# Rows of A turned later, and w0's third block ahead of a0's parts, in a two-layer LoRA kernel

**Profiler page.** The page is one execution under the profiler, slowest core; times in us unless marked ns, Lnnn a source line. Parts: engine busy times, 40 slices in busy tenths (PEclk is TensorE's granted clock), DMA queues, the critical chain, the costliest instruction groups (busy, mean ns, idle before and its releaser), DMA issues.

```text
span 88.7 us, 1974 instructions; the slowest of 8 cores (87.9 to 88.7 us)
## 1 busy us (share of the span) xinstructions
PE 77.5 (87%) x619; PEld 76.3 (86%) x619; DVE 51.8 (58%) x109; ACT 44.6 (50%) x101; POOL 6.7 (8%) x16
## 2 busy tenths in 40 slices
PE   0007999959999999799999999999999999999970
PEld 0006899959999999699999999999999999999960
DVE  2022555476995395899999919868292421625330
ACT  0633624387890575768977728274470503433140
POOL 0098600000400000000000000000000000000000
DMA  0779999999529789999999920000000000000014
GB/s 1 159 203 285 218 336 288 296 303 369 211 74 337 201 269 302 362 305 315 296 349 343 368 107 4 0 0 7 0 4 0 0 0 0 0 7 0 0 68 168
DMA packets 7513, 14.54 MB, mean 164 GB/s; under 512 B 976, under 2 KB 2000, under 8 KB 7376
## 3 DMA queue, kind: packets, MB, share of 16 engines
q1 hardware_dynamic: 6192, 10.36, 36.7%
q0 software_dynamic: 736, 3.47, 12.5%
q10 hardware_dynamic: 576, 0.59, 2.9%
HBM read 13.90 MB, written 0.52 MB: 163 GB/s over the span
## 4 chain that ended last, share of the span: by engine, by line
PE 56%; DMA 28%; POOL 5%; issue 4%; POOLq 1%; DVE 1%; ACT 1%; SPq 0%; DVEq 0%; ACTq 0%
PE gu_bank L547 34%; DMA ffn_raw<-ffn_dram 25%; PE out_bank L547 20%; POOL a_raw L217 3%; DMA rows_sb<-rows_dram 3%; PE rank_bank L547 2%; POOLq L51 1%; POOL b_raw L217 1%; ACT wgu_hi L258 1%; POOL tick L221 1%; DVE x_raw L541 1%; DVE h_raw L417 0%; ACT silu_sb L285 0%; SPq L206 0%; DVE rows_sb L433 0%
## 5 line engine op out<-in xcount | busy, mean ns | idle before, releaser
L547 PE MATMUL gu_bank<-x_parts,wgu_hi 128*128 128x256 f32 x176 | 25.3, 284 | 0.5 <-DVE h_raw L417 0.5
L547 PEld LDWEIGHTS gu_bank<-x_parts,wgu_hi 128*128 128x128 f32 x176 | 23.0, 192 | 0.7 <-issue 0.7
L547 PE MATMUL out_bank<-h_parts,wd_hi 128*128 128x256 f32 x88 | 16.4, 283 | 0.0
L384 DVE TENSOR_TENSOR wgu_lo<-ffn_raw,wgu_hi 128x512 fp32r<-128x512 f32 x22 | 15.1, 689 | 2.0 <-ACT wgu_hi L258 1.3
L547 PE MATMUL gu_bank<-x_parts,wgu_lo 128*128 128x256 f32 x88 | 15.2, 284 | 0.0
L258 ACT CAST wgu_hi<-ffn_raw 128x512 fp32r<-128x512 f32 x22 | 13.6, 622 | 1.2 <-DMA ffn_raw<-ffn_dram 1.1
L547 PEld LDWEIGHTS out_bank<-h_parts,wd_hi 128*128 128x128 f32 x88 | 13.7, 192 | 0.0
L547 PEld LDWEIGHTS gu_bank<-x_parts,wgu_lo 128*128 128x128 f32 x88 | 12.6, 192 | 0.0
L547 PE MATMUL out_bank<-h_parts,wd_lo 128*128 128x256 f32 x44 | 12.5, 283 | 0.0
L417 DVE TENSOR_TENSOR h_raw<-gu_bank,silu_sb 128x256 f32<-128x256 f32 x11 | 4.6, 422 | 11.6 <-ACT silu_sb L285 11.6
L285 ACT ACTIVATE silu_sb<-gu_bank 128x256 f32<-128x256 f32 x11 | 4.2, 381 | 13.7 <-PE gu_bank L547 13.7
(11 more groups left out here) (105 smaller groups left out, 117.4 us busy)
## 6 DMA issues: line engine op xcount, KB each, us to landing
ffn_raw<-ffn_dram SPq DMA_DIRECT2D x33, 256.0 KB, 10.5
w_raw<-w_dram SPq DMA_DIRECT2D x3, 256.0 KB, 7.1
x_raw<-x_dram ACTq DMA_DIRECT2D x2, 128.0 KB, 3.4
w_raw<-w_first_dram SPq DMA_DIRECT2D x2, 128.0 KB, 5.0
x_raw<-x_dram ACTq DMA_DIRECT2D x1, 256.0 KB, 6.2
out_dram<-x_raw SPq DMA_DIRECT2D x1, 256.0 KB, 2.3
out_dram<-x_raw SPq DMA_DIRECT2D x2, 128.0 KB, 1.8
mask_sb<-mask_dram SPq DMA_DIRECT2D x1, 128.0 KB, 8.3
```

Of the source, the lines that this page charges most:

```text
L384: return nc.vector.tensor_tensor(lo, raw, f32(hi), ALU.subtract)
L547: return nc.tensor.matmul(out, w, v, start=start, stop=stop, skip_group_check=True)
```

**Starting point.**

| what | before |
|---|---|
| time, median of 3 runs | 90.47 us (90.08 to 91.28) |
| the profiled execution's own time | 90.28 us |
| its span (slowest of 8 cores) | 88.7 us (the cores: 87.9 to 88.7) |
| TensorE busy | 77.5 us, 87% of the span |
| VectorE, ScalarE, GpSimd busy | 51.8, 44.6, 6.7 us |
| DMA moved | 14.54 MB, mean 164 GB/s |
| granted TensorE clock | 1.00 in every stretch of this core |

**Computes.**

```python
def layer0(x, ids0):                       # H = 512 -> 512
    result = einsum('bsd,od->bso', x, base_weight) + base_bias
    h = einsum('bsd,brd->bsr', x, lora_A_w[ids0])
    return result + einsum('bsr,bor->bso', h, lora_B_w[ids0])

def layer1(x, ids1):                       # F = 1376, rank 16, SCALE = 0.5
    def lora_add(base, inp, A, B):
        t = einsum('bri,bni->bnr', A[0][ids1], inp)
        return base + einsum('bor,bnr->bno', B[0][ids1], t) * SCALE
    gate = lora_add(einsum('bnh,fh->bnf', x, W_gate), x, A_gate, B_gate)
    up   = lora_add(einsum('bnh,fh->bnf', x, W_up),   x, A_up,   B_up)
    act  = silu(gate) * up
    return lora_add(einsum('bnf,hf->bnh', act, W_down), act, A_down, B_down)

x = x + layer0(x, ids0)
x = x + layer1(x, ids1)                    # x: (64, 32, 512) float32
```

**Patch.**

- `a0T`'s rows are turned where they were, but the third block of w0 (`w0_tiles(2)`) now comes ahead of the products with a0's parts. On ScalarE and VectorE the first layer's rank product `t` is split ahead of B's rows (`bw`).
- The gate and up rows of A are turned behind `b_rows`; its down rows in three pieces inside the second layer, the last ones through `rank_bank`.
- The loads of the start are dealt anew to the two queues. SyncE no longer waits for the last gather, and the gathers' order is changed.
- The mask and the identity are made by GpSimd and no longer loaded; only the bias is.

```diff
-        const_sb = sb("const_sb", [P, P + KT])
-        ident_raw, bias_sb = const_sb[:, 0:P], const_sb[:, P:]
+        ident_raw = sb("ident_raw", [P, P])[:]
+        bias_sb = sb("bias_sb", [P, KT])[:]
...
+        band_sb = silu_sb[1][:]
...
-        adT_bank = gu_bank
+        adT_bank = [gu_bank[2], gu_bank[2], rank_bank]
...
+            def load_x(i):
+                sp.dma_start(x_raw[:, slice(*X_CUTS[i])], t[f"x{i}"]).then_inc(x_in[i], 16)
+
             sp.dma_start(rows_sb[:], t["rows"]).then_inc(rows_in, 16)
-            sp.dma_start(w0_raw[:, 0, HALVES[0]], t["w0_first"][0]).then_inc(w0_first_in[0], 16)
+            load_x(0)
             sp.dma_start(w0_raw[:, 0, HALVES[1]], t["w0_first"][1]).then_inc(w0_first_in[1], 16)
             load_w0(1)
+            load_x(2)
+            load_w0(2)
             sp.wait_ge(gathered, 1)
-            load_w0(2)
             load_w0(3)
-            sp.dma_start(mask_sb, t["mask"]).then_inc(mask_in, 16)
+            sp.dma_start(bias_sb, t["bias"]).then_inc(bias_in, 16)
             pieces = [(j, s, arrived[j]) for j in range(J) for s, arrived in enumerate((gate_in, up_in, wd_in))]
             pieces.sort(key=lambda piece: piece[0] + 2 * (piece[1] == 2))
             for n, (j, s, arrived) in enumerate(pieces):
-                if n in (0, 2, 4, 7):
-                    sp.wait_ge(gathered, {0: 2, 2: 4, 4: 5, 7: 6}[n])
+                if n in (2, 4):
+                    sp.wait_ge(gathered, n // 2 + 1)
                 sp.dma_start(ffn_raw[:, j, s], t["ffn"][j, s]).then_inc(arrived, 16)
...
+            nc.gpsimd.memset(mask_sb, 1.0).then_inc(ones_ready, 1)
+            pool.wait_ge(ones_ready, 1)
+            nc.gpsimd.affine_select(ident_raw, mask_sb[:, 0:P], [[-1, P]], ALU.is_equal, 0.0, base=0,
+                                    channel_multiplier=1).then_inc(ident_raw_ready, 1)
+            nc.gpsimd.affine_select(band_sb, mask_sb, [[-R, NSEQ], [0, SEQ]], ALU.is_ge, 0.0, base=0,
+                                    channel_multiplier=1).then_inc(band_ready, 1)
+            pool.wait_ge(band_ready, 1)
+            nc.gpsimd.affine_select(mask_sb, band_sb, [[R, NSEQ], [0, SEQ]], ALU.is_ge, 0.0, base=R - 1,
+                                    channel_multiplier=-1).then_inc(mask_ready, 1)
+
             ids0, ids1 = rows_sb[:, 0, 0:1], rows_sb[:, 0, 1:2]
             cut = BGU_FIRST * 2 * P
             pool.wait_ge(row_ready, 1)
             gather(a0_raw[:], a0_in, t["a0"], ids0)
             issued(0)
+            gather(b0_raw[:], b0_in, t["b0"], ids0)
             gather(a_raw[:, 0:2 * H], agu_in, t["a_gu"], ids1)
+            gather(a_raw[:, 2 * H:], ad_in, t["a_d"], ids1)
             issued(1)
-            gather(b0_raw[:], b0_in, t["b0"], ids0)
+            gather(b_raw[:, 0:cut], b_in[0], t["b_first"], ids1)
             issued(2)
-            gather(a_raw[:, 2 * H:], ad_in, t["a_d"], ids1)
-            issued(3)
-            gather(b_raw[:, 0:cut], b_in[0], t["b_first"], ids1)
-            issued(4)
-            pool.wait_ge(gate_in[1], 16)
+            pool.wait_ge(up_in[2], 16)
             gather(b_raw[:, cut:], b_in[1], t["b_rest"], ids1)
-            issued(5)
         @block.scalar
         def _(act):
-            for i, cut in enumerate(X_CUTS):
-                act.dma_start(x_raw[:, slice(*cut)], t[f"x{i}"]).then_inc(x_in[i], 16)
-            act.dma_start(const_sb[:], t["const"]).then_inc(const_in, 16)
+            act.dma_start(w0_raw[:, 0, HALVES[0]], t["w0_first"][0]).then_inc(w0_first_in[0], 16)
             act.wait_ge(zeroed, 1)
             nc.scalar.activation(silu_sb[0][:, 0:1], zeros[:], ACT.Silu)
+            act.dma_start(x_raw[:, slice(*X_CUTS[1])], t["x1"]).then_inc(x_in[1], 16)
...
                 act.wait_ge(w0_first_in[half], 16)
                 nc.scalar.copy(w0_tile(0)[0][:, own], w0_raw[:, 0, own]).then_inc(w0_hi_ready, 1)
-                x_split(half)
+                if half == 0:
+                    x_split(0)
             w0_split(1)
+            x_split(1)
             x_split(2)
-            act.wait_ge(const_in, 16)
+            act.wait_ge(ident_raw_ready, 1)
             nc.scalar.copy(ident[:], ident_raw).then_inc(ident_ready, 1)
             w0_split(2)
             act.wait_ge(a0T_done, 1)
             nc.scalar.copy(a0T_hi[:].rearrange("p k c -> p (k c)"), a0T_bank[:]).then_inc(a0T_hi_ready, 1)
             w0_split(3)
+            t_split(1)
             act.wait_ge(b0_in, 16)
             nc.scalar.copy(bw_hi[:], b0_raw[:]).then_inc(bw_hi_ready, 1)
-            t_split(1)
-            agu_split(0)
-            agu_split(1)
             wgu_split(0, 0)
-            ad_split(0)
             wgu_split(0, 1)
+            act.wait_ge(bias_in, 16)
             for m in range(KT):
                 act.wait_ge(l0_done, m + 1)
                 nc.scalar.activation(x1_parts[:, m, 0, :], out_tile(m), ACT.Identity,
                                      bias=bias_sb[:, m:m + 1]).then_inc(x1_hi_ready, 1)
+            agu_split(0)
+            agu_split(1)
+            wgu_split(1, 0)
+            wgu_split(1, 1)
+            ad_split(0)
             ad_split(1)
             ad_split(2)
-            wgu_split(1, 0)
-            wgu_split(1, 1)
-            ad_split(3)
-            ad_split(4)
-            bgu_split(0)
             wgu_split(2, 0)
+            wgu_split(2, 1)
             act.wait_ge(rankgu_done, 1)
             parts = rank_bank[:].rearrange("p (q part n) -> p q part n", q=NQ, part=2)
             nc.scalar.copy(ranklo_sb[:], parts[:, :, 1]).then_inc(ranklo_ready, 1)
-            wgu_split(2, 1)
-            bgu_split(1)
+            bgu_split(0)
             for s in range(2):
                 act.wait_ge(tgu_raw_ready, s + 1)
                 nc.scalar.copy(tgu_hi[:, s], tgu_raw[:, s]).then_inc(tgu_hi_ready, 1)
+            bgu_split(1)
             bgu_split(2)
-            wd_split(0)
             wgu_split(3, 0)
             wgu_split(3, 1)
+            ad_split(3)
+            ad_split(4)
+            wd_split(0)
...
-                x_rest(half)
+                if half == 0:
+                    x_rest(0)
             w0_rest(1)
+            x_rest(1)
             x_rest(2)
             w0_rest(2)
             dve.wait_ge(a0T_hi_ready, 1)
             rest(a0T_lo[:].rearrange("p k c -> p (k c)"), a0T_bank[:],
                  a0T_hi[:].rearrange("p k c -> p (k c)")).then_inc(a0T_lo_ready, 1)
             w0_rest(3)
+            dve.wait_ge(rank0_done, 1)
+            dve.wait_ge(mask_ready, 1)
+            nc.vector.tensor_tensor(t_raw[:], rank_bank[:, 0:TOK], mask_sb, ALU.mult).then_inc(t_raw_ready, 1)
+            t_rest(1)
             dve.wait_ge(bw_hi_ready, 1)
             rest(bw_lo[:], b0_raw[:], bw_hi[:]).then_inc(bw_lo_ready, 1)
-            dve.wait_ge(rank0_done, 1)
-            dve.wait_ge(mask_in, 16)
-            nc.vector.tensor_tensor(t_raw[:], rank_bank[:, 0:TOK], mask_sb, ALU.mult).then_inc(t_raw_ready, 1)
-            t_rest(1)
-            agu_rest(0)
-            agu_rest(1)
             wgu_rest(0, 0)
-            ad_rest(0)
             wgu_rest(0, 1)
+            dve.wait_ge(bias_in, 16)
             for m in range(KT):
...
+            agu_rest(0)
+            agu_rest(1)
+            wgu_rest(1, 0)
+            wgu_rest(1, 1)
+            ad_rest(0)
             ad_rest(1)
             ad_rest(2)
-            wgu_rest(1, 0)
-            wgu_rest(1, 1)
-            ad_rest(3)
-            ad_rest(4)
-            bgu_rest(0)
             wgu_rest(2, 0)
+            wgu_rest(2, 1)
...
-            wgu_rest(2, 1)
+            bgu_rest(0)
             for s in range(2):
                 dve.wait_ge(tgu_hi_ready, s + 1)
                 rest(tgu_lo[:, s], tgu_raw[:, s], tgu_hi[:, s]).then_inc(tgu_lo_ready, 1)
             bgu_rest(1)
             bgu_rest(2)
             wgu_rest(3, 0)
+            wgu_rest(3, 1)
+            ad_rest(3)
+            ad_rest(4)
...
-            pe.wait_ge(const_in, 16)
+            pe.wait_ge(ident_raw_ready, 1)
             pe.wait_ge(a0_in, 16)
             for k in range(KT):
                 last = nc.tensor.transpose(a0T_bank[:, cols(k)], a0_raw[:, cols(k)], ident_raw)
             for m in range(KT):
                 mm(out_tile(m), ident[:], x_lo[:, m])
                 mm(out_tile(m), ident[:], x_hi[:, m])
+            w0_tiles(2)
             pe.wait_ge(a0T_hi_ready, 1)
             for k in range(KT):
                 mm(rank_bank[:, 0:TOK], a0T_hi[:, k], x_hi[:, k], start=(k == 0))
             for k in range(KT):
                 last = mm(rank_bank[:, 0:TOK], a0T_lo[:, k], x_hi[:, k], stop=(k == KT - 1))
             last.then_inc(rank0_done, 1)
-            w0_tiles(2)
-            pe.wait_ge(agu_in, 16)
-            agu_transposes(0)
-            agu_transposes(1)
-
             pe.wait_ge(w0_lo_ready, KT + 1)
             w0_rows(KT - 1, 0)
             w0_rows(KT - 1, 1)
-            pe.wait_ge(ad_in, 16)
```

(34 more changed lines are left out.)

**Forecast.** TensorE was taken to bound the kernel, 77.5 of 88.7 us. Removed pauses 1.48, new pause 1.8 and handovers 0.2 made 0.5 worse, the start 1.6 better: 1.1 us off 90.47, 89.4 us, range 88.3 to 90.8.

**Effect.** New time over old: 1.032, so slower.

| | before | after |
|---|---|---|
| time, median of 6 runs | 90.46 us (90.03 to 91.28) | 93.19 us (92.39 to 93.99) |
| ratio | | 1.032, 95% interval 1.027 to 1.037 |
| span of the profiled execution | 88.7 us (own time 90.28) | 92.4 us (own time 93.99) |
| its cores | 87.9 to 88.7 us | 87.8 to 92.4 us |
| TensorE busy, slowest core | 77.5 us | 80.7 us |

The account below looks back on a forecast made before the run.

Parts of the forecast that it names:

- the forecast's other terms: Beside the new pause: 0.2 us added for handovers in layer two, 1.48 of removed pauses, 1.6 gained at the start.
- The pause was foreseen: Ahead of b_rows: mask, t_hi, bw_hi, bw_lo take about 2.5 us, w0 matmuls cover 0.72, new pause about 1.8.
- The gain at the start: Kernel start: w0's second block arrives 1.2 us sooner and the fast matmul pace comes 0.4 sooner, 1.6 better.
- The two removed pauses: TensorE's pauses before A's down rows (0.93 us) and before gate block 3 (0.55) go, together 1.48.
- The warning named: GpSimd's mask and identity operations delay gathers by 1.5 us, a0's rows hold TensorE, new pause stands fully: about 91.0 us.

**Why the prediction was wrong.**

It forecast 89.4 us (88.3 to 90.8), a little faster than before; the kernel took 93.19 us, 3.2% more than before. The main cause is TensorE's new pause of 1.95 us between the rank products of the first layer and its first B rows. It costs its length on every core, and on 29 of 48 cores the granted clock then fell to half for a while, which costs such a core another 1.5 us. Putting w0's third block alone back between the two brought the kernel to 1.0015 of before; filling the pause with useless matmuls, which shortens nothing, took the falls away and brought it to 1.018. With B's rows split ahead of t again the pause was 1.05 us, no core fell, and the kernel took 1.010 of before. What the forecast had to set against the pause, 1.6 us at the start and 1.48 us of removed pauses, did not show in the kernel's time: the kernel with the block put back has a pause of only 0.51 us, for which the forecast's other terms give 2.4 us less than before (0.51 + 0.2 - 1.48 - 1.6), and it took as long as before.

- **The pause was foreseen, with 1.8 us.** The way over mask, `t_hi`, `bw_hi` and `bw_lo`, put at 2.5 us, less 0.72 us of cover by TensorE held: the pause is 1.94 to 1.95 us on all cores. This step was right.
- **What a pause does to the clock was left out of the sum.** The trace before had no pause above 1.15 us behind the start, with the clock at or very near 1.00 (mean 0.998 on one core, 1.000 on the others), so it did not show this price; but a new pause longer than any in the trace deserved a rival with a chance of its own. It cost 1.4% of the time, about 1.3 us where the sum had nothing. By the Trainium skill, page "TensorE: Matmul & The Clock Gate", section "Part 1: The HAM clock gate", this gate passes either half or all of the clock, 1.2 or 2.4 GHz, and nothing between. The trace agrees: 0.50 or 1.00 inside the stretch; 0.981 is the mean of a whole span.
- **The gain at the start, put at 1.6 us, is the step that failed most.** It was read from one core of one execution and added in full. On the mean of the eight cores most of it came: TensorE began w0's second block at 9.17 us instead of 10.24, and on core 2 at 8.25 us and on core 7 at 8.57 us, against 9.86 to 10.50 us on the eight cores before. The slowest core did not: 10.16 us, then the slow pace until 15.4 us. Two things held it. The block's load was there for ScalarE at 8.98 us, only 0.6 us sooner than the 9.60 us of before (1.2 us was the estimate), and x's second part was now split behind it, which kept the matmuls 0.56 us more. With that order put back, beside the third block, the kernel took 0.985 of before, against 1.0015 with the third block alone; the two ran on different chips, so how much the order is worth stays open. The time of eight cores is that of the worst start, not of the mean one.
- **The two removed pauses, 0.93 and 0.55 us, were worth little.** They were real on core 1, whose page was read. Of the other cores four had no wait for the down rows at all, and the one before gate block 3 was 0.55 us on core 1 alone. Those four ended at 87.9 to 88.5 us, only 0.2 to 0.8 us ahead; taking a pause from the slowest core can gain no more than the distance to the next.
- **The warning named was not the one that came.** GpSimd's four operations were to delay the gathers by 1.5 us. They were over at 2.8 us, and the first gather, which waits for its row numbers, began at 4.40 us on core 0 against 4.50 us on core 1 before.

The account of the slowest core after (core 5, 92.4 us) against core 0 before (87.9 us), which both began their products with the identity at 13.5 us: turned rows gone from ahead of B's rows -1.8 us (0.79 and 1.01), the pause +1.95, the slow pace of the start lasting to 15.41 instead of 14.04 us about +0.6, the stretch behind the first B rows +2.1 (the same rows turned there, and small waits), the fall of the clock +1.5. The sum is 4.4 us of the 4.5. The turned rows alone cost nothing net worth naming: they are 1.8 us out, and the stretch behind the first B rows is 1.5 to 2.2 us longer on the cores that did not fall.

**What to carry to other kernels.**

Before moving work away from between a producer and its consumer, add up the chain between them (here 2.49 us from the rank products to the first B rows, on two engines) and what is left to cover it (0.55 us; of the 0.72 us of TensorE's work the rest lay ahead of the chain); two moves that are harmless alone (1.0015 and 1.001) can together leave it bare. Price a new pause of TensorE twice, by its length and by the clock behind it, and if it can't be removed try to keep it short or filled. In a kernel of eight cores read every core's timeline, not the slowest one's alone: a gain counts only when the core that will be last gets it.

**What was not expected of the hardware.**

The clock falls after a pause of 1.95 us, not in it: TensorE was back at full pace for 1.1 us on core 5 (21.11 to about 22.2 us); on core 4, whose B rows start at 19.22 us, it was at half almost at once. The fall hit 29 of 48 cores with the same pause, so one profile of one core can miss it wholly; 80 of 80 cores with a pause of 1.05 us kept 1.00, or within 0.01 of it. The long pause is not needed for every fall: on another chip, where no pause was as long, 2 of 136 cores of the kernel before and 1 of 80 with w0's third block moved alone had a mean of 0.978 to 0.982. What let these fall is not known.

The slow pace of the start is as uneven. In the same execution of the changed kernel the matmuls reached 0.12 us each at 10.4 us on core 0 and at 15.4 us on core 5, having begun at 6.4 and 4.9 us, while the profile gives a clock of 1.00 all that time. So the clock row does not show the slow start; the pace of the matmuls does. The Trainium skill, page "TensorE: Matmul & The Clock Gate", section "Part 1: The HAM clock gate", says that the slow start varies from run to run of one kernel; these traces show it from core to core within one execution.
